# Causal mask by a TensorE product, a third value buffer, and context halves one step sooner

**Profile.** One profiled execution on the slowest core, in us unless ns is written; L12 is line 12 of the kernel. 1 busy time (PEld: TensorE's weight loads), 2 busy tenths in 40 slices (PEclk: granted clock), 3 DMA queues, 4 the chain that ended last, 5 costly groups with the idle time before them and its releaser, 6 DMA issues.

```text
span 239.7 us, 4292 instructions; the slowest of 8 cores (234.8 to 239.7 us)
## 1 busy us (share of the span) xinstructions
PE 178.9 (75%) x1651; PEld 115.1 (48%) x1651; DVE 193.3 (81%) x319; ACT 157.5 (66%) x375; POOL 26.0 (11%) x41
## 2 busy tenths in 40 slices
PE   0319898966659468866985796499968699999964
PEld 0218694222326345543663564367836557644431
DVE  0899794657379999999999949978689896788991
ACT  2330621102898999999998499668599799853421
POOL 0200000030110000000010002000000000021860
PEclk9999999799985999999999599955899999999979
DMA  5999999959799679399258268990599606000002
GB/s 145 251 348 278 329 323 326 316 132 141 223 196 254 130 143 275 64 257 143 49 88 132 47 96 139 142 151 3 87 208 202 112 0 123 1 0 3 0 0 88
DMA packets 27587, 35.60 MB, mean 149 GB/s; under 512 B 18472, under 2 KB 18856, under 8 KB 27568
## 3 DMA queue, kind: packets, MB, share of 16 engines
q1 hardware_dynamic: 24688, 24.85, 36.7%
q0 software_dynamic: 2880, 10.49, 28.0%
HBM read 40.97 MB, written 0.52 MB: 173 GB/s over the span
## 4 chain that ended last, share of the span: by engine, by line
DVE 42%; PE 17%; SPq 14%; DMA 12%; ACT 9%; issue 5%; POOL 1%; DVEq 0%; ACTq 0%
DVE region L856 7%; DMA region<-ctx 6%; PE ps L573 6%; SPq L359 5%; DVE FI L714 4%; DVE region L899 4%; DVE WR L751 3%; DMA WR<-pieces 3%; SPq L361 3%; PE ps L538 3%; ACT ps L1071 3%; DVE FM L707 3%; PE ps L472 3%; ACT ps L1131 2%; SPq L349 2%
## 5 line engine op out<-in xcount | busy, mean ns | idle before, releaser
L499 PE MATMUL ps<-lnT,WR 128*128 128x256 f16 x384 | 57.1, 289 | 23.7 <-ACT ps L1071 16.3
L1071 ACT ACTIVATE ps<-ps,RQ 128x256 f32<-128x256 f32 x144 | 57.9, 544 | 4.8 <-PE ps L499 4.2
L499 PEld LDWEIGHTS ps<-lnT,WR 128*128 128x128 f16 x384 | 34.5, 102 | 45.0 <-ACT ps L1071 32.8
L1131 ACT ACTIVATE ps<-ps,RO 128x256 f32<-128x256 f32 x98 | 37.3, 570 | 4.6 <-PE ps L573 4.4
L573 PE MATMUL ps<-region,WR 128*128 128x256 f16 x256 | 35.2, 287 | 5.3 <-ACT ps L1131 2.5
L573 PEld LDWEIGHTS ps<-region,WR 128*128 128x128 f16 x256 | 23.8, 101 | 15.6 <-issue 8.8
L1190 POOL DMA_DIRECT2D WR<-pieces x20 | 11.2, 563 | 128.5 <-PE ps L499 79.4
L1086 ACT ACTIVATE region<-ps,SQ 128x256 f32<-128x256 f32 x48 | 22.4, 571 | 0.1
L856 DVE TENSOR_TENSOR region<-region,CT 128x512 f32<-128x512 f32 x32 | 20.6, 688 | 0.0
L714 DVE TENSOR_TENSOR FI<-FA,FI 128x1408 f16<-128x1408 f32 x12 | 19.2, 1619 | 0.1
L1024 ACT ACTIVATE FT<-FA 128x1408 bf16<-128x1408 bf16 x12 | 17.3, 1442 | 0.8 <-DMA FA<-ff 0.8
(11 more groups left out here) (117 smaller groups left out, 263.2 us busy)
## 6 DMA issues: line engine op xcount, KB each, us to landing
WR<-pieces POOLq DMA_DIRECT2D x20, 512.0 KB, 6.9
FA<-ff SPq DMA_DIRECT2D x12, 704.0 KB, 9.1
region<-ctx_t SPq DMA_DIRECT2D x8, 514.0 KB, 17.9
region<-ctx SPq DMA_DIRECT2D x8, 512.0 KB, 15.2
WR<-wq_t SPq DMA_DIRECT2D x1, 1024.0 KB, 13.1
WR<-wk SPq DMA_DIRECT2D x1, 1024.0 KB, 14.5
X<-x SPq DMA_DIRECT2D x1, 512.0 KB, 5.0
out<-region SPq DMA_DIRECT2D x2, 256.0 KB, 2.1
```

The lines of the kernel that those rows point to most:

```text
L499: mm = pe.matmul(ps[:, PROJECT_BANK[b], m * TOK:(m + 1) * TOK], w, lnT[:, z, g], start=(g == 0 and m == 0 and z == 0), stop=(z == 1), skip ...
L1071: ins = act.activation(at, at, ACT.Identity, scale=RQ[:, g, 2 * u + m:2 * u + m + 1])
L1131: ins = act.activation(at, at, ACT.Identity, scale=RO[:, h, n:n + 1])
```

**Timings so far.**

| what | us |
|---|---|
| median of 3 runs | 241.61 (238.8 to 241.72) |
| the profiled execution, its time | 241.48 |
| its span on the slowest core | 239.7 |
| VectorE (DVE) busy | 193.3 (81%) |
| TensorE (PE) busy | 178.9 (75%) |
| ScalarE (ACT) busy | 157.5 (66%) |
| VectorE in the chain that ended last | 42% |
| TensorE in that chain | 17% |

**Computes.**

```python
q = _dequant_matmul(hidden_states, qw_q, scales_q)   # 32 heads of 128
k = _dequant_matmul(hidden_states, qw_k, scales_k)   # 8 heads
v = _dequant_matmul(hidden_states, qw_v, scales_v)
...
q = _apply_rope(q, cos, sin)
k = _apply_rope(k, cos, sin)
...
scores = jnp.einsum('bhqd,bhkd->bhqk', q, k) / math.sqrt(HD)
causal = jnp.tril(jnp.ones((s, s), dtype=bool))      # s = 32
scores = jnp.where(causal[None, None], scores, jnp.finfo(scores.dtype).min)
attn = jax.nn.softmax(scores.astype(jnp.float32), axis=-1).astype(q.dtype)
ctx = jnp.einsum('bhqk,bhkd->bhqd', attn, v)
ctx = ctx.transpose(0, 2, 1, 3).reshape(b, s, NH * HD)
return _dequant_matmul(ctx, qw_o, scales_o)
```

**Patch.** The mask, bf16 zeros and -3.0e38, is multiplied by an identity and opens the accumulation of the scores in PSUM; the scores are added to it, and VectorE's minimum with the mask goes. The value buffer has three slots in place of two. The high half of a context is taken in the step in which the context is made, and the low half one step sooner than before and ahead of that step's other attention work. One zero point and some parts of the feed-forward quantisation change their steps.

```diff
-    i = np.arange(P) % S
-    causal = np.where(np.arange(S)[None, :] <= i[:, None], np.float32(3.0e38), np.float32(NEG))
+    behind = (np.arange(P)[:, None] % S > np.arange(P)[None, :] % S) * np.float32(-3.0e38)
+    causal = (np.ascontiguousarray(behind.astype(np.float32)).view(np.uint32) >> 16).astype(np.uint16).view(np.float32)
...
-        causal = CT[:, 3 * S:4 * S]
+        causal = CT[:, 3 * S:5 * S].bitcast(BF16)
...
-        V = a.take([2, 2, NT, HD])
+        V = a.take([3, 2, NT, HD])
...
-        CONTEXT_STEP, HIGH_STEP, LOW_STEP = (18, 21), (19, 22), (20, 23)
+        CONTEXT_STEP, HIGH_STEP, LOW_STEP = (18, 21), (18, 21), (19, 22)
...
-        POINT_STEP = {3: 2, 5: 3, 6: 4, ...}
+        POINT_STEP = {3: 2, 4: 3, 6: 4, ...}
...
-        FF_PART_STEP = {2: (2, (0, 1)), 3: (2, (2, 3)), 4: (2, (4,)), 5: (2, (5, 6)),
+        FF_PART_STEP = {2: (2, (0,)), 3: (2, (1, 2)), 4: (2, (3,)), 5: (2, (4, 5)), 6: (2, (6,)),
...
             def scores(p, q):
...
                 if p >= 1:
-                    pe.wait_ge(s_step, 7 * p - 6)
+                    pe.wait_ge(s_step, 6 * p - 5)
+                pe.wait_ge(identb_ready, 1)
+                for kv in range(2):
+                    pe.matmul(ps[:, 3 + kv, q * P:(q + 1) * P], identb, causal, start=True, stop=False, skip_group_check=True)
...
-                                           QR[at, p % 2, o, h, b * P:(b + 1) * P], start=(n == 0),
-                                           stop=(n == len(SCORE_TERMS) - 1))
+                                           QR[at, p % 2, o, h, b * P:(b + 1) * P], start=False,
+                                           stop=(n == len(SCORE_TERMS) - 1), skip_group_check=True)
...
-                            mm = pe.matmul(context_bank(j)[:, kv * REP:(kv + 1) * REP, q], V[at, p % 2, kv, q],
+                            mm = pe.matmul(context_bank(j)[:, kv * REP:(kv + 1) * REP, q], V[at, p % 3, kv, q],
...
             def softmax_1(p):
...
-                    ins = v.transpose(S1[:, kv * NT * P:(kv + 1) * NT * P], ps[:, 3 + kv, 0:NT * P])
+                    ins = v.transpose(S2[:, kv * NT * P:(kv + 1) * NT * P], ps[:, 3 + kv, 0:NT * P])
                 ins.then_inc(s_step, 1)
                 v.wait_ge(s_step, n + 1)
-                v.tensor_tensor(rows(S2), rows(S1), table(causal, 16), ALU.min).then_inc(s_step, 1)
+                v.tensor_reduce(smax, rows(S2), AX.X, ALU.max).then_inc(s_step, 1)
                 v.wait_ge(s_step, n + 2)
-                v.tensor_reduce(smax, rows(S2), AX.X, ALU.max).then_inc(s_step, 1)
-                v.wait_ge(s_step, n + 3)
                 v.tensor_tensor(rows(S1), rows(S2), smax.unsqueeze(2).to_broadcast([P, 16, S]), ALU.subtract).then_inc(s_step, 1)
...
                 for pair in range(PAIRS):
                     since = s - PAIR_STEPS * pair
+                    if since in LOW_STEP:
+                        context_low(pair, LOW_STEP.index(since))
                     if since == TURN_KEY_STEP:
                         turn_key(pair)
...
-                    if since in LOW_STEP:
-                        context_low(pair, LOW_STEP.index(since))
...
             def values_turned(p):
                 act.wait_ge(v_tr, p + 1)
-                wait(act, c_done, ROUNDS * (p - 1))
-                act.activation(V[:, p % 2].rearrange("p m q c -> p (m q c)"), ps[:, V_BANK], ACT.Copy).then_inc(v_ready, 1)
+                wait(act, c_done, ROUNDS * (p - 2))
+                act.activation(V[:, p % 3].rearrange("p m q c -> p (m q c)"), ps[:, V_BANK], ACT.Copy).then_inc(v_ready, 1)
```

More of the change, by code:

```diff
@@ L41 @@
 NB_ROWS = D // MX
-NEG = float(np.finfo(np.float32).min)
 LN_EPS = 1e-5
@@ L127, in build @@
         small = sb("small", [524], F32)
-        REGION = 22272
+        REGION = 22528
         region = sb("region", [REGION], F32)
@@ L149, in build @@
         cosT, sinT = CT[:, 0:S].unsqueeze(1).to_broadcast([P, 2, S]), CT[:, S:3 * S].rearrange("p (h i) -> p h i", h=2)
-        causal = CT[:, 3 * S:4 * S]
-        own = CT[:, 4 * S:4 * S + NT * B].rearrange("p (t b) -> p t b", t=NT)
-        mhalf = CT[:, 4 * S + NT * B:4 * S + NT * B + 1]
-        ident = CT[:, 4 * S + NT * B + 1:4 * S + NT * B + 1 + P]
+        causal = CT[:, 3 * S:5 * S].bitcast(BF16)
+        own = CT[:, 5 * S:5 * S + NT * B].rearrange("p (t b) -> p t b", t=NT)
+        mhalf = CT[:, 5 * S + NT * B:5 * S + NT * B + 1]
+        ident = CT[:, 5 * S + NT * B + 1:5 * S + NT * B + 1 + P]
         sm = Space(small, 0, 524)
@@ L302, in build @@
         SOFTMAX_1_HEAD, EXP_HEAD, SOFTMAX_2_HEAD = {5: 3}, {7: 3}, {8: 3}
-        POINT_STEP = {3: 2, 5: 3, 6: 4, 8: 5, 10: 6, 12: 7, 14: 8, 16: 9, 18: 10, 20: 11, 22: 12, 23: 13, 25: 14}
+        POINT_STEP = {3: 2, 4: 3, 6: 4, 8: 5, 10: 6, 12: 7, 14: 8, 16: 9, 18: 10, 20: 11, 22: 12, 23: 13, 25: 14}
         LOAD_UNIT = {**{2 * i - 5: i for i in range(4, 13)}, 20: 13, 21: 14, 22: 15, 23: 16}
@@ L872, in softmax_1 @@
                 wait(v, p_ready, p)
-                n = 7 * p
+                n = 6 * p
                 for kv in range(2):
-                    ins = v.transpose(S1[:, kv * NT * P:(kv + 1) * NT * P], ps[:, 3 + kv, 0:NT * P])
+                    ins = v.transpose(S2[:, kv * NT * P:(kv + 1) * NT * P], ps[:, 3 + kv, 0:NT * P])
                 ins.then_inc(s_step, 1)
                 v.wait_ge(s_step, n + 1)
-                v.tensor_tensor(rows(S2), rows(S1), table(causal, 16), ALU.min).then_inc(s_step, 1)
+                v.tensor_reduce(smax, rows(S2), AX.X, ALU.max).then_inc(s_step, 1)
                 v.wait_ge(s_step, n + 2)
-                v.tensor_reduce(smax, rows(S2), AX.X, ALU.max).then_inc(s_step, 1)
-                v.wait_ge(s_step, n + 3)
                 v.tensor_tensor(rows(S1), rows(S2), smax.unsqueeze(2).to_broadcast([P, 16, S]), ALU.subtract).then_inc(s_step, 1)
             def softmax_2(p):
-                n = 7 * p
+                n = 6 * p
                 v.wait_ge(s_exp, p + 1)
                 v.tensor_reduce(ssum, rows(S2), AX.X, ALU.add).then_inc(s_step, 1)
+                v.wait_ge(s_step, n + 4)
+                v.reciprocal(srec, ssum).then_inc(s_step, 1)
                 v.wait_ge(s_step, n + 5)
-                v.reciprocal(srec, ssum).then_inc(s_step, 1)
+                v.tensor_tensor(rows(S1), rows(S2), srec.unsqueeze(2).to_broadcast([P, 16, S]), ALU.mult).then_inc(s_step, 1)
                 v.wait_ge(s_step, n + 6)
-                v.tensor_tensor(rows(S1), rows(S2), srec.unsqueeze(2).to_broadcast([P, 16, S]), ALU.mult).then_inc(s_step, 1)
-                v.wait_ge(s_step, n + 7)
                 wait(v, c_done, ROUNDS * (p - 1))
@@ L1091, in values_turned @@
                 act.wait_ge(v_tr, p + 1)
-                wait(act, c_done, ROUNDS * (p - 1))
-                act.activation(V[:, p % 2].rearrange("p m q c -> p (m q c)"), ps[:, V_BANK], ACT.Copy).then_inc(v_ready, 1)
+                wait(act, c_done, ROUNDS * (p - 2))
+                act.activation(V[:, p % 3].rearrange("p m q c -> p (m q c)"), ps[:, V_BANK], ACT.Copy).then_inc(v_ready, 1)
             def exp_s(p):
-                act.wait_ge(s_step, 7 * p + 4)
+                act.wait_ge(s_step, 6 * p + 3)
                 act.activation(S2, S1, ACT.Exp, scale=ASCALE).then_inc(s_exp, 1)
```

**Estimate beforehand.** VectorE and ScalarE were taken as full in projection and attention, with VectorE the limit after the change. Gain 5.2 - 1.0 - 0.3, about 4 us, gave 237.6 us, range 234.5 to 241.0.

**After the run.** The kernel now needs 1.0% less time.

The changed kernel took 238.32 us (median of 20 runs, 236.09 to 240.37) beside 240.75 us for the kernel before on the same chip. The ratio is 0.9899 with a 95% interval of 0.9875 to 0.9922: faster by 1.0%, or 2.4 us (1.9 to 3.0), and within the 2% that counts as no change. Executions in which one die was over 1% longer than the other at a lower clock, or which lay over 1.5% above the fastest, are left out of the ratios and of the counts of cores (4 of the 20 of the changed kernel).

A forecast was written before the change was run, and what follows sets the result against it.

The forecast's parts named there:

- The ring: Projection and attention: VectorE's late low half delays TensorE's second context 5.5 us, ScalarE's value copy 8.4 us; VectorE later idles 6.9 us.
- The gap of 3.07 us at 143 us: VectorE's single longest wait for the high halves, counted in full as gain once the ring of waits is cut.
- The minima: Four VectorE minima of 0.69 us removed, three inside the projections: 2.1 us, showing late or in part up to 131 us.
- less what ScalarE's own load keeps, which I put at 1 us: Projection and attention phase: deduction of 1 us from the 5.2 us gain, for ScalarE's own work.
- gross gain: VectorE as the limit gains its 2.1 us of minima plus the 3.07 us gap, about 5.2 us before deductions.
- The price on TensorE: 16 mask products cost at most 2.4 us over four pairs, in TensorE's gaps; about 0.3 us ahead of the last softmax.
- The way to the slower side: In-order ScalarE and VectorE wait for a context awaiting probabilities, losing some 2 us for each of three pairs: about 243.5 us.

**Why the prediction was right in its direction, with more gain than the result shows.**

**The main cause.** Two things make the kernel faster: a ring of waits over three engines is cut, and VectorE, which had 42 to 43% of the chain that ended last on seven of eight cores, does 2.8 us less. On a chip where no core of the changed kernels had a mean granted clock below 0.89, the buffer, the sooner halves and the moved quantisation parts alone brought 3.1 us, the mask product alone 1.6 us, and all together 5.0 us (4.1 to 5.8) of 241.75. In the comparison that is the measured result it was 2.4 us (1.9 to 3.0) of 240.75.

**The ring, forecast right.** The prediction said that VectorE's late low half holds TensorE's second context, which holds ScalarE's copy of the values, after which VectorE itself runs dry. ScalarE's wait before that copy was 8.4 us on the slowest core and 3.7 to 8.4 us over the eight. With the third buffer alone it was gone on every core, and the kernel took 0.9911 of the time before. With the sooner halves alone it was 2.7 to 3.9 us, and the ratio 0.9941. Together, with the moved parts, they gave 0.9901 on the same chip, less than the sum, as both cut the same ring. The minimum is not wholly apart from it: with the mask product alone the wait was 3.3 to 5.3 us on two chips.

**Its size, in part luck.** The gap of 3.07 us at 143 us was counted as the ring's worth, and 3.1 us (2.0 to 4.1) was measured for the buffer, halves and moved parts together. But the gap is one of five waits of VectorE for a high half, read on the core where they were long. In the whole change the gap that answers to it is 0.53 us, while the sum of these waits fell only from 5.9 to 4.3 us on average over the cores. That the two sizes agree does not show that it was that gap.

**The minima, forecast right in size, wrong in when they pay.** The sum had 2.1 us for three minima of 0.69 us, and held that ScalarE, busy for 30.6 of 31 us, would let that show late or in part. Between the whole change and all but the mask lay 0.0078 of 241.75 us, 1.9 us, and the mask alone brought 1.6 us there and 1.15% of 241.9, 2.8 us, on another chip. The full ScalarE was that of one core: in the same stretch from 100 to 131 us the eight cores have it busy for 28.68 to 30.70 us. The Trainium skill (VectorE: DVE Perf Modes, the errata section) gives an fp32 tensor_tensor add of 512 elements as (512 + 151) / 0.96, 691 ns. The trace agrees with its 693 ns for the minimum.

**The step that missed: "less what ScalarE's own load keeps, which I put at 1 us".** The forecast's gross gain was 5.2 us, less this 1 us and 0.3 us for the products. In the result 2.4 us arrived, so 2.5 us were kept where 1 us was put. On the chip with all cores of the changed kernel high, the ratio says 5.0 us, as if nothing was kept, and the medians 4.2 us, as if 1 us was. So the runs do not fix this term. Nor do they show that it was ScalarE's load: after the change the chain runs through the loop of TensorE's group and ScalarE's rescale (ScalarE 27 to 30% of the chain on all eight cores, VectorE 12 to 17%), so what a core gains also hangs on TensorE's speed. The projections' lines, first the kernel before and then the changed one, on core 6 (clock 0.949 and 0.962) and on core 4 (0.837 and 0.839), with shortest, median and longest duration in ns and the first and last start:

```profile
L499 PE MATMUL ps<-lnT,WR x384: 269/273/421, 59.2 to 151.6; 128*128 128x256 f16 x192
```

```profile
L499 PE MATMUL ps<-lnT,WR x384: 289/306/421, 56.2 to 150.3; 128*128 128x256 f16 x192
```

```profile
L499 PE MATMUL ps<-lnT,WR x384: 269/273/421, 57.1 to 146.3; 128*128 128x256 f16 x192
```

```profile
L499 PE MATMUL ps<-lnT,WR x384: 290/306/421, 57.2 to 150.0; 128*128 128x256 f16 x192
```

The median matmul takes 306 in place of 273 ns at the lower clock in either kernel. From first to last the projections went from 92.4 to 89.2 us on core 6, and from 94.1 to 92.8 us on core 4: 3.2 against 1.3 us. The slower matmuls count in part only. The same group after the change on core 6 and on core 4, with its busy time and the idle time before it:

```profile
L499 PE MATMUL ps<-lnT,WR 128*128 128x256 f16 x384 | 55.8, 286 | 20.4 <-ACT ps L1072 16.4 <-DVE WR L754 1.0 <-issue 0.2
```

```profile
L499 PE MATMUL ps<-lnT,WR 128*128 128x256 f16 x384 | 64.4, 318 | 14.6 <-ACT ps L1072 13.0 <-DVE WR L754 0.8
```

They are busy for 8.6 us longer at the lower clock, TensorE idles 5.8 us less before them, and the stretch is 3.6 us longer. In the kernel before it was 7.6 us of busy time (64.1 against 56.5) and 1.7 us of stretch.

On a chip with cores at both clocks the cores' mean spans say the same: the change gained 4.5 us at the high clock and 3.0 us at the low one, and the kernel before lost 0.8 us to the low clock where the changed one lost 2.3 us (234.4 less 232.1). The difference of 1.5 us has a range of 0 to 2.8 us, and the clock was not set on purpose: its part rests on sorting cores of one chip.

**What the clock does not explain.** The metric is the slowest core. The changed kernel took 238.32 us in the result, where 68 of 128 core measurements lay below 0.89, 237.74 us on a chip with 30 of 48 low, and 237.51 us on one with none. The two counted executions of the result with no core low took 238.02 and 237.4 us, the other 14 had a median of 238.3 us. As far as these three comparisons show it, the low clock is worth some 0.2 to 0.8 us of the metric (237.51 against 237.74 and 238.32 us), while the gains lie 2.6 us apart, 2.4 against 5.0. The kernel before is a further part: its median was 240.75, 241.26 and 241.75 us in the three comparisons, 1.0 us apart, and the ratio on the last chip gives 0.8 us more than its medians.

**Luck in the number.** The forecast of 237.6 us lies 0.7 us from the 238.32 measured, though its gain of 4 us was 1.6 us too large for that comparison. It started from the 241.61 us of three runs, and in the comparison the kernel before took 240.75 us.

**The price on TensorE, right on the path.** It was put at no more than 2.4 us in all and 0.3 us on the path. The 16 products are busy for 2.2 to 2.7 us on the eight cores, over that bound on four of them, and the whole change with the 16 products left out took 237.46 in place of 237.74 us.

**The way to the slower side, seen but small.** ScalarE, with its high half pulled forward, does wait for the context: 2.4 us in three waits on the slowest core, where it was 0.5 us before, and 1.3 to 2.8 us over the eight, where it was 0.3 to 1.2 us. The forecast feared 2 us for each of three pairs.

**What stays open.** The same change gave 0.9899 in the result and 0.9848 on a chip with about the same share of cores at the low clock (68 of 128, 30 of 48). The intervals barely touch, at 0.9875 and 0.9876. What else differs was not found. The moved zero point and quantisation parts were never run alone, so their share of the 3.1 us is not known.

**What to carry to other kernels.**

A short wait of one engine can be a link of a ring: follow who waits for whom until the ring closes, and cut it by a buffer or an earlier step. Two cuts of one ring do not add up, while taking work from the engine that leads the chain did add to them. A wait read on the slowest core is the extreme of eight: read the others before it is priced. When a change moves the chain from one engine to another, ask what the new path is sensitive to: here it was probably TensorE's clock, which took 0.8 us of a core's mean span before and 2.3 us after. A change of 1% should be compared with the kernel before on the same chip, with the clocks of all cores beside it.

**What the runs showed of the hardware.**

The mean granted clock went with the chip and with pairs of cores, not with the kernel. On one chip 4 of 152 core measurements of the kernel before lay below 0.89, on another 54 of 80, in the same program. In the profiled run of the changed kernel cores 4 and 5 of the second die had 0.839 and 0.836, and cores 6 and 7 of that die 0.962 and 0.948. On core 5 the granted clock stood at 0.81 from 66 to 100 us and at 0.78 from 100 to 131 us, while TensorE was busy for 27.84 of 34 and 26.67 of 31 us. So this is no idle engine at 1.2 GHz, but a clock between its two levels of 1.2 and 2.4 GHz, while it works. The kernel before shows it most plainly, from 100 to 131 us on core 4 and on core 6:

```profile
100.00:131.00 31.00, 25.89 (x288) 16.42 (x286) 30.41 (x54) 29.71 (x75) 2.63 (x5) 0.81 0.64 120
```

```profile
100.00:131.00 31.00, 23.28 (x291) 15.26 (x289) 30.42 (x51) 29.12 (x75) 2.64 (x6) 1.00 0.65 119
```

Cores 2 to 5, two of either die, had 0.81 in that stretch, and the other four 1.00. On core 4 each of its eight pieces (of 4 us, the last of 3 us) has 0.81, so it is not an average of two other levels.

The Trainium skill (TensorE: Matmul & The Clock Gate, the note on the peak-current limiter in Part 1) says that dense matmuls on three cores of a die take the whole die to 13/16 of the clock, 1.95 GHz. The trace agrees with the level: 13/16 is 0.8125, and the four cores show 0.81. It does not agree with the whole die, as the other two cores of either die had 1.00 in the same stretch, and there the measurement decides.
